# Two gate scales by two small packets and a product with ones, and a new order of the start, in a gated cross-attention and mixture-of-experts kernel

## The chip, the cores and the metric

The kernel runs on one core of one Trainium2 chip. The metric is the device time of one execution in microseconds, as the median of several runs. A profile of one execution goes with it; its times are counted from the start of its span.

## What is computed

The reference, cut to what matters:

```python
# x (32, 128, 128), ctx_1024 (32, 128, 128), itok (128,) in 0..31, g_xattn and g_ffn: one number each
x = x + tanh(g_xattn[0]) * einsum('bsd,sod->bso', layernorm(x), ctx_1024[itok])
x = x + tanh(g_ffn[0]) * ffn(layernorm(x))

def ffn(x):       # for each token
    shared = relu(xt @ sW1 + sb1) @ sW2 + sb2
    probs = softmax(xt @ router_W + router_b)          # 15 experts
    cw = top 3 of probs, the others zero
    h = relu(einsum('nd,edh->neh', xt, eW1) + eb1)
    routed = einsum('ned,ne->nd', einsum('neh,ehd->ned', h, eW2) + eb2, cw)
    return shared + routed
```

So there are 4096 tokens of width 128. Each position of the sequence is multiplied by the context matrix that `itok` names, scaled by the tanh of the first gate; then 16 small two-layer networks (15 experts and a shared one) are applied, scaled by the tanh of the second gate.

## The kernel before

The tokens are worked on in 8 chunks of 512 (16 positions by 32 batches). A chunk is laid out as 4 tiles of 128 tokens. For each chunk there are a first layer norm, the cross product with 16 picked context matrices, a second layer norm, the router with its gates, and then 16 steps, one for each network: `first(c, u)` makes a 128x512 tile in one of the banks `z`, VectorE and ScalarE turn it into `t`, `t_hi` and `t_lo`, and `second(c, u)` adds the result into `y_bank`. The norms, cross product and router of the later chunks are put between these steps by tables of step numbers (`AB_1`, `A_2`, ...). Every engine has its own program, written out by hand, and the engines meet at semaphores.

What the change touches is the start, before the first step:

- SP's queue issues half of chunk 0's x, the 32 context matrices in five pieces (8, 8, 8, 4 and 4 matrices, line 322), chunk 1's x, and then the weights and biases (lines 325 to 336). Behind them, on the same queue, stand `gather(1)` (16 transfers of one context matrix each for chunk 1, line 293), `write_gates(0)` (line 300), `load_x(2)`, `spread_gates(0)` (line 310, the gates of experts 4 and up of chunk 0, copied to all partitions through DRAM) and `gather(2)`.
- ScalarE's queue issues the indices `itok`, the other half of chunk 0's x, and the two scales, each broadcast to the 128 partitions of `scales_in` (lines 836 and 837).
- GpSimd makes the identity `ident`. TensorE waits for it and works through `keep_awake(24, y_bank)`, 24 transposes of the identity whose result nobody reads. Then it transposes the context matrices four at a time, `transpose_ctx(m)` for m = 0 to 7 (line 493), each group of four in a bank `z[m % 4]`. `CTX_GROUPS` says which piece a group needs: groups 0 and 1 the first piece, 2 and 3 the second, 4 and 5 the third, 6 the fourth, 7 the last.
- ScalarE copies the even groups from the bank to `ctxT` (line 959), VectorE the odd ones (line 1088); group 7 is shared, two matrices each. Groups 4 to 7 reuse banks, so they wait for the copies of groups 0 to 3.
- VectorE takes the statistics of chunk 0's x (`stats1`, `means1`), GpSimd makes the reciprocal root (`rsqrt1(0)`), and VectorE normalizes (`norm1_first`, line 1081) between its copies of groups 1 and 3. TensorE transposes the result (`transpose_xn(0)`, line 508) between groups 3 and 4, and ScalarE copies it to `xnT` (`copy_xnT(0)`, line 867). `x_first()` puts x itself through the identity into the banks in which the cross product is then summed (line 515).
- The tanh of the two scales is taken on ScalarE (line 986). When all nine copies of groups are done, VectorE picks and scales 10 matrices for chunk 0 (line 1285), ScalarE 6 (line 995), and `cross_first` multiplies with them (line 526).
- `keep_awake(12, y_bank)` stands ahead of `cross_first(0)`.

TensorE's order at the start:

```python
keep_awake(24, y_bank)
for m in range(0, 4):
    transpose_ctx(m)
transpose_xn(0)
for m in range(4, 6):
    transpose_ctx(m)
x_first()
for m in range(6, CTX_BANKS):
    transpose_ctx(m)
keep_awake(12, y_bank)
cross_first(0)
```

Of the kernel before, what the change touches and what calls it, by code (L numbers as in the profile page):

```python
# [8 lines left out]
ACT = mybir.ActivationFunctionType  # L9
# [6 lines left out]
def gated_moe_block(nc, x, itok, ctx_w, g_xattn, g_ffn, router_W, router_b, sW1, sb1, sW2, sb2,  # L16
# [14 lines left out]
    P = 128  # L31
# [5 lines left out]
    HALF = TOK // 2  # L37
# [68 lines left out]
    with ctx:  # L106
        def sb(name, shape, dt=F32):
            return ctx.enter_context(nc.sbuf_tensor(name, shape, dt))
# [4 lines left out]
        def sem(name):  # L113
            return ctx.enter_context(nc.semaphore(name))
# [7 lines left out]
        ident = sb("ident", [P, P])  # L122
# [24 lines left out]
        router_w = sb("router_w", [P, NE])  # L147
        router_bias = sb("router_bias", [P, E])
        idx_raw, idx_neg, idx = sb("idx_raw", [1, S], I32), sb("idx_neg", [1, S], I32), sb("idx", [1, S], I32)
        scales_in, scales = sb("scales_in", [P, 2]), sb("scales", [P, 2])  # L150
        b1rows, b2rows, off_rows = sb("b1rows", [NE, H]), sb("b2rows", [NE, D]), sb("off_rows", [3 * BLOCK, D], F32R)
        b1T, neg_b1T = sb("b1T", [P, NE]), sb("neg_b1T", [P, NE])
        off_b1 = sb("off_b1", [P, E, BLOCK])
# [25 lines left out]
        y_bank = ps("y_bank", [P, TOK])  # L179
# [15 lines left out]
        out_stored = [sem(f"out_stored{p}") for p in range(2)]  # L195

        (ident_made, neg_ident_made, zeros_set, fillers_set, selector_made, idx_step, idx_ready, router_padded, router_split,
         scales_ready) = (sem(n) for n in
            ("ident_made", "neg_ident_made", "zeros_set", "fillers_set", "selector_made", "idx_step", "idx_ready", "router_padded",
             "router_split", "scales_ready"))  # L200
        (ctx_transposed, ctx_copied_act, ctx_copied_dve, picked_act, picked_dve, w1_hi_made, w2_hi_made, w1_lo_summed, w1_lo_act,
         w1_lo_pool, w2_lo_summed, w2_lo_act, w2_lo_pool) = (sem(n) for n in
            ("ctx_transposed", "ctx_copied_act", "ctx_copied_dve", "picked_act", "picked_dve", "w1_hi_made", "w2_hi_made",
# [33 lines left out]
        CTX_BANKS = NMAT // TILES  # L237
# [136 lines left out]
        def _(pool):  # L374
            pool.memset(ident[:, :], 0.0).then_inc(ident_made, 1)
            pool.wait_ge(ident_made, 1)
            pool.affine_select(out=ident[:, :], in_=ident[:, :], compare_op=ALU.not_equal, fill=1.0,  # L377
                               base=0, pattern=[[-1, P]], channel_multiplier=1).then_inc(ident_made, 1)
            pool.wait_ge(ident_made, 2)
            pool.tensor_tensor(selector[:, :], ident[0:PARTS_ROWS, 0:NE], ident[0:PARTS_ROWS, 2 * BLOCK:PARTS_ROWS],  # L380
                               ALU.add).then_inc(selector_made, 1)
# [101 lines left out]
        def _(pe):  # L483
# [13 lines left out]
            def transpose_xn(c):  # L497
                if c == 0:
                    pe.wait_ge(xn_early, 1)
                elif c == 1:  # L500
                    pe.wait_ge(first_lo, 1)
                    pe.wait_ge(ln1_done, 2)
                else:
                    pe.wait_ge(x2_hi_made, c - 1)
                    pe.wait_ge(x2_lo_made, c - 1)
                    pe.wait_ge(ln1_done, 2 * c)
                for i in range(TILES):
                    mm = nc.tensor.transpose(flip_bank[:, i * P:(i + 1) * P], xn[:, i, :], ident[:, :])  # L508
                mm.then_inc(xn_transposed, 1)

            def x_first():

# [225 lines left out]
            def keep_awake(n, bank):  # L738

                for _ in range(n):  # L740
                    nc.tensor.transpose(bank[:, 0:P], ident[:, :], ident[:, :])  # L741
# [18 lines left out]
                                 start=False, stop=True).then_inc(w1_lo_summed, 1)  # L760

            pe.wait_ge(ident_made, 2)
            keep_awake(24, y_bank)
            for m in range(0, 4):
                transpose_ctx(m)
            transpose_xn(0)
            for m in range(4, 6):
                transpose_ctx(m)
            x_first()
            for m in range(6, CTX_BANKS):  # L770
                transpose_ctx(m)
            keep_awake(12, y_bank)
            cross_first(0)
            cross_first(1)
            sum_w1(0)
# [57 lines left out]
        def _(act):  # L833
            act.dma_start(idx_raw[:, :], itok.rearrange("(a n) -> a n", a=1)).then_inc(idx_loaded, 16)
            load_x(act, 0, (2, 3))
            act.dma_start(scales_in[:, 0:1], g_xattn.partition_broadcast(P)).then_inc(scales_loaded, 16)
            act.dma_start(scales_in[:, 1:2], g_ffn.partition_broadcast(P)).then_inc(scales_loaded, 16)

            def norm1(c, half):
                if half == 0:  # L840
# [20 lines left out]
            def copy_xnT(c):  # L861
                act.wait_ge(xn_transposed, c + 1)
                if c == 1:
                    act.wait_ge(first_cross, 2)
                if c > 1:
                    act.wait_ge(att_done, c - 1)
                nc.scalar.activation(xnT[:, :, :].rearrange("p i t -> p (i t)"), flip_bank[:, :], ACT.Copy)\
                  .then_inc(xnT_copied, 1)
# [103 lines left out]
            def hi_w2(a, b):  # L972
                act.wait_ge(w2_loaded[a // 8], 32 if a < 8 else 16)
                nc.scalar.activation(w2_hi[:, a:b, :].rearrange("p e h -> p (e h)"),
                                     w2_raw[:, a:b, :].rearrange("p e h -> p (e h)"), ACT.Copy).then_inc(w2_hi_made, 1)

            act.wait_ge(idx_ready, 1)
            at = nc.values_load_multi_w_load_instructions(
                idx[0:1, PICK_ACT:POS], engines=(act.engine,), min_val=0, max_val=NMAT - 1,
                skip_runtime_bounds_check_because="brought into range on the chip")[1]  # L980
            copy_ctx(0)
            copy_ctx(2)
            copy_xnT(0)
            copy_ctx(4)
            act.wait_ge(scales_loaded, 32)
            nc.scalar.activation(scales[:, :], scales_in[:, :], ACT.Tanh).then_inc(scales_ready, 1)
            copy_ctx(6)
            copy_ctx(7, 0, 2)
            act.wait_ge(scales_ready, 1)
            act.wait_ge(ctx_copied_act, CTX_COPIES_ACT)  # L990
            act.wait_ge(ctx_copied_dve, CTX_COPIES_DVE)
# [70 lines left out]
        def _(dve):  # L1062
# [210 lines left out]
            stats1(0)  # L1273
            means1(0)
            copy_ctx(1)
            norm1_first()
            copy_ctx(3)
            copy_ctx(5)
            copy_ctx(7, 2, 2)
            dve.wait_ge(scales_ready, 1)  # L1280
# [103 lines left out]
```

## Time and profile before

| | before |
|---|---|
| median of 3 runs | 242.97 us (242.94 to 243.0) |
| the profiled execution, its own time | 243.32 us |
| its span | 241.5 us |
| TensorE matmul busy | 231.0 us (96%) |
| VectorE busy | 180.3 us (75%) |
| GpSimd busy | 163.4 us (68%) |
| ScalarE busy | 140.7 us (58%) |

The span is the stretch from the first to the last recorded work of the profiled execution; 1.8 us of its own time lie around it. The busy time of an engine is the time in which it had an instruction in work, and says nothing of whether anyone waited for it. PE is TensorE's matmul, PEld its weight load, DVE VectorE, ACT ScalarE, POOL GpSimd; ACTq and SPq are the queues from which ScalarE and SP issue transfers.

### The profile page before, as it was taken

To read this page: it belongs to the slowest core of one execution; us is meant where nothing else is said; L and a number is where in the kernel's file an instruction comes from. 1 tells how busy PE (TensorE), PEld (TensorE's weight loads), DVE (VectorE), ACT (ScalarE), POOL (GpSimd) and SP (SyncE) were. 2 spreads that over 40 slices of the span, in tenths; PEclk is the share of its full clock that TensorE was granted. 3 is DMA by queue.
4 is the path that set the end of the run, shared out by engine and by line. 5 is a ranking of instruction groups with operands and counts; after the bars stand their busy time and mean duration, and the time that the engine had idled before them with its cause. 6 is when DMAs were issued, how large, how long until landed. Compare 5 with 4: busy or idle time off the path is not lost.

```text
span 241.5 us, 4832 instructions
## 1 busy us (share of the span) xinstructions
PE 231.0 (96%) x1356; PEld 186.4 (77%) x1356; DVE 180.3 (75%) x524; ACT 140.7 (58%) x270; POOL 163.4 (68%) x182
## 2 busy tenths in 40 slices
PE   7899996999999999999999999999999999999993
PEld 7767764788778887888788888888788878887881
DVE  4678797977879587977797687867797597845561
ACT  0587859466735883569437772677356645554441
POOL 5224876688985867596758866796469754897840
PEclk9999999999999999999999999999999999999999
DMA  6893398439873599359926951296019801790101
GB/s 191 271 325 114 103 339 285 118 103 304 288 250 97 143 384 340 117 134 391 320 68 197 406 191 58 86 359 262 0 51 320 332 1 49 266 387 3 45 0 43
DMA packets 30492, 46.73 MB, mean 194 GB/s; under 512 B 4329, under 2 KB 22794, under 8 KB 28418
## 3 DMA queue, kind: packets, MB, share of 16 engines
q1 hardware_dynamic: 29984, 46.17, 57.5%
q10 hardware_dynamic: 482, 0.26, 0.4%
q8 instruction: 11, 0.18, 0.3%
q14 instruction: 15, 0.12, 0.2%
HBM read 36.73 MB, written 2.34 MB: 162 GB/s over the span
## 4 chain that ended last, share of the span: by engine, by line
PE 69%; SPq 10%; DVE 8%; DMA 5%; issue 4%; ACT 2%; POOL 1%; DVEq 0%; ACTq 0%; POOLq 0%
PE z L630 9%; PE y_bank L662 9%; PE y_bank L660 9%; PE y_bank L661 9%; PE z L632 9%; PE z L631 9%; SPq L293 8%; DMA gates_all<-in_ctx 3%; PE att_bank L546 2%; DVE t_all L1240 2%; DMA gates_all<-gates_scratch 2%; PE att_bank L606 1%; PE small_bank L692 1%; PE flip_bank L508 1%; PE z L493 1%
## 5 line engine op out<-in xcount | busy, mean ns | idle before, releaser
L449 POOL TENSOR_TENSOR t_lo<-t_all,t_hi 128x512 fp32r<-128x512 f32 x97 | 127.0, 1322 | 44.2 <-ACT t_hi L953 43.8
L953 ACT ACTIVATE t_hi<-t_all 128x512 fp32r<-128x512 f32 x128 | 79.0, 627 | 66.2 <-DVE t_all L1240 64.9
L1240 DVE SCALAR_TENSOR_TENSOR t_all<-z,neg_b1T,gates_all 128x512 f32<-128x512 f32 x120 | 87.8, 743 | 34.2 <-PE z L632 29.2
L630 PE MATMUL z<-x_hi,w_hi 128*128 128x512 f32 x126 | 52.7, 418 | 0.0
L660 PE MATMUL y_bank<-t_hi,w_hi 128*128 128x512 f32 x128 | 50.2, 392 | 0.0
L662 PE MATMUL y_bank<-t_lo,w_hi 128*128 128x512 f32 x128 | 50.1, 392 | 0.0
L661 PE MATMUL y_bank<-t_hi,w_lo 128*128 128x512 f32 x128 | 49.9, 389 | 0.0
L632 PE MATMUL z<-x_hi,w_lo 128*128 128x512 f32 x126 | 49.3, 391 | 0.0
L631 PE MATMUL z<-x_lo,w_hi 128*128 128x512 f32 x126 | 49.2, 390 | 0.0
L1249 DVE TENSOR_TENSOR t_lo<-t_all,t_hi 128x512 fp32r<-128x512 f32 x31 | 26.7, 862 | 5.9 <-ACT t_hi L953 5.8
L662 PEld LDWEIGHTS y_bank<-t_lo,w_hi 128*128 128x128 f32 x128 | 24.0, 188 | 5.4
L661 PEld LDWEIGHTS y_bank<-t_hi,w_lo 128*128 128x128 f32 x128 | 24.1, 188 | 5.3
L660 PEld LDWEIGHTS y_bank<-t_hi,w_hi 128*128 128x128 f32 x128 | 24.0, 188 | 5.0
L630 PEld LDWEIGHTS z<-x_hi,w_hi 128*128 128x128 f32 x126 | 23.7, 188 | 5.2 <-issue 1.9
L632 PEld LDWEIGHTS z<-x_hi,w_lo 128*128 128x128 f32 x126 | 23.6, 188 | 5.2
L631 PEld LDWEIGHTS z<-x_lo,w_hi 128*128 128x128 f32 x126 | 23.8, 189 | 3.5
L857 ACT ACTIVATE xn<-x_sb,shift,rstd 128x128 f32<-128x128 f32 x28 | 12.2, 483 | 6.5 <-POOL shift L430 6.5
L845 ACT ACTIVATE xn<-x_sb,shift,rstd 128x128 f32<-128x128 f32 x28 | 12.1, 483 | 0.2 <-POOL shift L410 0.2
L741 PE MATMUL y_bank<-ident 128*128 128x128 f32 x39 | 7.3, 363 | 1.5 <-POOL ident L377 1.5
L403 POOL TENSOR_TENSOR rstd<-var_eps,minus_half 128x4 f32<-128x4 f32 x8 | 8.3, 1040 | 0.7
L1067 DVE BATCH_NORM_STATS2 bn<-x_sb 128x6 f32<-128x128 f32 x32 | 6.9, 277 | 1.4 <-DMA x_sb<-in_x 1.4
L741 PEld LDWEIGHTS y_bank<-ident 128*128 128x128 f32 x39 | 6.7, 192 | 1.5 <-POOL ident L377 1.5
(172 smaller groups left out, 261.5 us busy)
## 6 DMA issues: line engine op xcount, KB each, us to landing
gates_all<-gates_scratch SPq DMA_DIRECT2D x16, 1024.0 KB, 7.0
ctx_of_pos<-ctxT SPq DMA_DIRECT2D x112, 64.0 KB, 2.4
gates_all<-gates_scratch SPq DMA_DIRECT2D x14, 512.0 KB, 4.6
gates_all<-gates_scratch SPq DMA_DIRECT2D x8, 768.0 KB, 8.6
x_sb<-in_x SPq DMA_DIRECT2D x30, 64.0 KB, 2.1
out_dram<-out_sb SPq DMA_DIRECT2D x30, 64.0 KB, 1.7
gates_all<-in_ctx SPq DMA_DIRECT2D x3, 512.0 KB, 6.4
gates_all<-in_ctx SPq DMA_DIRECT2D x2, 256.0 KB, 8.2
```

The lines of the kernel that those rows point to most:

```text
L293: sp.dma_start(ctx_of_pos[c % 2][:, n, :], ctxT[:, bass.ds(at[n - own[0]], 1), :].rearrange("p a o -> p (a o)"))\
L449: pool.tensor_tensor(t_lo[n][:, :], t[n], t_hi[n][:, :].bitcast(F32), ALU.subtract).then_inc(t_lo_made_pool, 1)
L630: nc.tensor.matmul(zu, w1_hi[:, u, :], x2_hi[p][:, :], start=True, stop=False)
L631: nc.tensor.matmul(zu, w1_hi[:, u, :], x2_lo[p][:, :], start=False, stop=False)
L632: nc.tensor.matmul(zu, w1_lo[:, u, :], x2_hi[p][:, :], start=False, stop=True).then_inc(z_done, 1)
L660: nc.tensor.matmul(y_bank[:, :], w2_hi[:, u, :], t_hi[n][:, :], start=c == 0 and u == 0, stop=False)
L661: nc.tensor.matmul(y_bank[:, :], w2_lo[:, u, :], t_hi[n][:, :], start=False, stop=False)
L662: mm = nc.tensor.matmul(y_bank[:, :], w2_hi[:, u, :], t_lo[n][:, :], start=False, stop=ends)
L741: nc.tensor.transpose(bank[:, 0:P], ident[:, :], ident[:, :])
L953: nc.scalar.activation(t_hi[n][:, :], t[n], ACT.Copy).then_inc(t_hi_made, 1)
L1240: nc.vector.scalar_tensor_tensor(t[n], z[u % Z_BANKS][:, :], neg_b1T[:, u:u + 1], gates_all[:, u - 1, :], ALU.max, ALU.mult).then_inc(t_re ...
L1249: nc.vector.tensor_tensor(t_lo[n][:, :], t[n], t_hi[n][:, :].bitcast(F32), ALU.subtract).then_inc(t_lo_made_dve, 1)
```

## The change

- The two scales are loaded to one partition (`scales_in` becomes 1x2), each as a single number, in the place of the two broadcasts. GpSimd fills a row of 128 ones (`ones_row`). TensorE multiplies the row of ones with the two numbers behind `transpose_ctx(3)`, which gives them on all partitions of `y_bank`; ScalarE takes the tanh from there.
- ScalarE gets a small copy of two columns of the identity into a tile that nobody reads (`awake`), ahead of its wait for the indices. The function table is loaded ahead of the first such instruction.
- TensorE's order becomes: `keep_awake(19)`, groups 0 to 3, the product with ones, groups 4 to 6, chunk 0's normalized x, group 7, `x_first()`, a wait for the tanh, `keep_awake(4)`, `cross_first(0)`.
- ScalarE copies `xnT` behind its last copy of a group, where before it was between groups 2 and 4.
- VectorE copies group 3 ahead of `norm1_first`, where before it was behind it.

```diff
-        scales_in, scales = sb("scales_in", [P, 2]), sb("scales", [P, 2])
+        scales_in, ones_row, scales = sb("scales_in", [1, 2]), sb("ones_row", [1, P]), sb("scales", [P, 2])
+        awake = sb("awake", [P, 2])
...
@@ GpSimd
                                base=0, pattern=[[-1, P]], channel_multiplier=1).then_inc(ident_made, 1)
+            pool.memset(ones_row[:, :], 1.0).then_inc(ones_set, 1)
             pool.wait_ge(ident_made, 2)
@@ TensorE
+            def spread_scales():
+
+                pe.wait_ge(ones_set, 1)
+                pe.wait_ge(scales_loaded, 32)
+                nc.tensor.matmul(y_bank[:, HALF:HALF + 2], ones_row[:, :], scales_in[:, :], start=True, stop=True)\
+                  .then_inc(scales_spread, 1)
...
             pe.wait_ge(ident_made, 2)
-            keep_awake(24, y_bank)
+            keep_awake(19, y_bank)
             for m in range(0, 4):
                 transpose_ctx(m)
+            spread_scales()
+            for m in range(4, 7):
+                transpose_ctx(m)
             transpose_xn(0)
-            for m in range(4, 6):
+            for m in range(7, CTX_BANKS):
                 transpose_ctx(m)
             x_first()
-            for m in range(6, CTX_BANKS):
-                transpose_ctx(m)
-            keep_awake(12, y_bank)
+            pe.wait_ge(scales_ready, 1)
+            keep_awake(4, y_bank)
             cross_first(0)
@@ ScalarE
-            act.dma_start(scales_in[:, 0:1], g_xattn.partition_broadcast(P)).then_inc(scales_loaded, 16)
-            act.dma_start(scales_in[:, 1:2], g_ffn.partition_broadcast(P)).then_inc(scales_loaded, 16)
+            act.dma_start(scales_in[:, 0:1], g_xattn.rearrange("(a n) -> a n", a=1)).then_inc(scales_loaded, 16)
+            act.dma_start(scales_in[:, 1:2], g_ffn.rearrange("(a n) -> a n", a=1)).then_inc(scales_loaded, 16)
...
+            act.wait_ge(ident_made, 2)
+            nc.scalar.activation(awake[:, :], ident[:, 0:2], ACT.Copy).then_inc(act_awake, 1)
             act.wait_ge(idx_ready, 1)
...
             copy_ctx(0)
             copy_ctx(2)
-            copy_xnT(0)
             copy_ctx(4)
-            act.wait_ge(scales_loaded, 32)
-            nc.scalar.activation(scales[:, :], scales_in[:, :], ACT.Tanh).then_inc(scales_ready, 1)
+            act.wait_ge(scales_spread, 1)
+            nc.scalar.activation(scales[:, :], y_bank[:, HALF:HALF + 2], ACT.Tanh).then_inc(scales_ready, 1)
             copy_ctx(6)
             copy_ctx(7, 0, 2)
+            copy_xnT(0)
@@ VectorE
             copy_ctx(1)
+            copy_ctx(3)
             norm1_first()
-            copy_ctx(3)
             copy_ctx(5)
```

## Rows read from the trace of the kernel before

**Rows 1.** The chain that ended last, where the copies of groups end: start us, us, what.

```profile
12.50 0.91 ACT ctxT L959 x2
```

**Rows 2.** Three stretches: us, length, busy us of each engine (instructions), PEclk, DMA share, GB/s.

```profile
4.00:5.50 1.50, 1.50 (x9) 1.50 (x8) 0.29 (x1) 0.00 (x0) 0.22 (x1) 1.00 1.04 378
5.50:8.00 2.50, 2.31 (x15) 2.07 (x13) 1.40 (x9) 1.87 (x2) 0.86 (x2) 1.00 0.62 190
8.00:9.50 1.50, 0.94 (x8) 0.86 (x8) 1.50 (x5) 0.26 (x2) 0.42 (x1) 1.00 0.94 349
```

**Rows 3.** ScalarE's DMA queue, 5.5 to 8.0, then 8.0 to 9.5: packets, MB, share.

```profile
q10 hardware_dynamic: 149, 0.00, 3.0%
...
q10 hardware_dynamic: 115, 0.00, 4.1%
```

**Rows 4.** Transfers, single ones: size, us from issue to landing.

```profile
gates_all<-in_ctx SPq DMA_DIRECT2D x1, 256.0 KB, 8.6
...
scales_in<-in_g_ffn ACTq DMA_DIRECT2D x1, 0.5 KB, 7.5
...
gates_all<-gates_scratch SPq DMA_DIRECT2D x1, 1024.0 KB, 4.3
```

**Rows 5.** SP's queue in order of time, 3.5 to 31 us: start us, us, what.

```profile
3.52 0.60 SPq L322 DMA_DIRECT2D gates_all<-in_ctx  x1
...
7.59 1.36 SPq L327 DMA_DIRECT2D router_w<-in_L_ffn_router_W  x1
8.99 0.45 SPq L328 DMA_DIRECT2D router_bias<-in_L_ffn_router_b  x1
...
11.38 1.77 SPq L334 DMA_DIRECT2D w_raw<-in_L_ffn_sW  x1
...
15.89 10.97 SPq L293 DMA_DIRECT2D ctx_of_pos<-ctxT  x16
...
29.74 1.30 SPq L310 DMA_DIRECT2D gates_all<-gates_scratch  x3
```

**Rows 6.** TensorE in order of time: start us, us, what [idle before <-releaser].

```profile
1.52 5.38 PE L741 MATMUL y_bank<-ident 128*128 128x128 f32 x24 [1.52 <-POOL ident L377]
6.69 1.11 PE L493 MATMUL z<-ident,gates_all 128*128 128x128 f32 x8
8.55 1.09 PE L493 MATMUL z<-ident,gates_all 128*128 128x128 f32 x8 [0.75 <-DMA gates_all<-in_ctx]
...
11.86 1.04 PE L493 MATMUL z<-ident,gates_all 128*128 128x128 f32 x8
...
37.92 0.63 PE L566 MATMUL flip_bank<-ident,xn 128*128 128x128 f32 x4 [1.79 <-ACT xn L857]
```

**Rows 7.** ScalarE and its queue in order of time.

```profile
2.60 0.45 ACTq L837 DMA_DIRECT2D scales_in<-in_g_ffn  x1
5.89 1.28 ACT L959 ACT_TABLE_LOAD   x1 [5.89 <-issue]
7.41 0.60 ACT L959 ACTIVATE ctxT<-z 128x512 f32<-128x512 f32 x1 [0.23 <-PE z L493]
...
10.32 0.60 ACT L867 ACTIVATE xnT<-flip_bank 128x512 f32<-128x512 f32 x1 [0.47 <-PE flip_bank L508]
```

**Rows 8.** VectorE in order of time.

```profile
2.15 1.27 DVE L1262 TENSOR_SCALAR idx_neg<-idx_raw 1x128 int32<-1x128 int32 x1 [2.15 <-DMA idx_raw<-in_itok_S]
...
8.46 1.11 DVE L1081 TENSOR_SCALAR xn<-x_sb,mean_var,rstd 128x128 f32<-128x128 f32 x4
9.69 0.69 DVE L1088 COPY ctxT<-z 128x512 f32<-128x512 f32 x1
...
13.62 2.05 DVE L1285 TENSOR_SCALAR ctx_of_pos<-ctxT,scales 128x128 f32 x10 [0.26 <-ACT ctxT L959]
...
34.17 0.75 DVE L1240 SCALAR_TENSOR_TENSOR t_all<-z,neg_b1T,gates_all 128x512 f32<-128x512 f32 x1
...
39.84 0.69 DVE L1153 TENSOR_TENSOR x_lo<-flip_bank,x_hi 128x512 fp32r<-128x512 f32 x1 [0.52 <-ACT x_hi L886]
```

More of the change, by code:

```diff
@@ L197, in gated_moe_block @@
         (ident_made, neg_ident_made, zeros_set, fillers_set, selector_made, idx_step, idx_ready, router_padded, router_split,
-         scales_ready) = (sem(n) for n in
+         scales_ready, ones_set, scales_spread, act_awake) = (sem(n) for n in
             ("ident_made", "neg_ident_made", "zeros_set", "fillers_set", "selector_made", "idx_step", "idx_ready", "router_padded",
-             "router_split", "scales_ready"))
+             "router_split", "scales_ready", "ones_set", "scales_spread", "act_awake"))
         (ctx_transposed, ctx_copied_act, ctx_copied_dve, picked_act, picked_dve, w1_hi_made, w2_hi_made, w1_lo_summed, w1_lo_act,
```

## The prediction, made before the change was run

> **What bounds the kernel now.** I read the page first (TensorE is busy nearly all the time), then the chain that ended last, then each engine in order of time over the first 35 us, then the DMA queues by stretch. The change touches only the first 14 us. There TensorE is busy, but much of it is keep-awake work that nobody reads, so its busy share says nothing; what counts is which wait ends last.
>
> The chain goes back from VectorE's first pick at 13.62 to ScalarE's two last copies of groups, 12.50 to 13.41 [rows 1, 8], and from them to TensorE's transposes of groups 6 and 7, 11.86 to 12.90 [rows 6]. Those are close behind their data: the last piece was issued at 3.52 and took 8.6 us, so it landed at 12.12 [rows 4, 5]. Earlier, groups 2 and 3 begin at 8.55 after 0.75 us of waiting for the second piece [rows 6]. So the start goes at the pace at which the context matrices land.
>
> That pace has a hole. From 4.0 to 5.5 us the transfers move 378 GB/s with the 16 DMA engines fully busy; from 5.5 to 8.0 only 190 GB/s at a share of 0.62; from 8.0 to 9.5 again 349 GB/s [rows 2]. Nothing was missing in the queue: all five pieces were issued by 4.12. What is new in the hole is ScalarE's queue, which works through the broadcasts of the scales: 149 packets of almost no bytes that hold the engines for 3.0% of the time [rows 3].
>
> **The change, part by part.**
>
> 1. *Two packets instead of two broadcasts.* The busy time of the small packets is tiny: 3.0% of 2.5 us and 4.1% of 1.5 us, 0.14 us in all [rows 3]. That is the lower bound of what they cost. The upper bound is the whole hole: 190 GB/s over 2.5 us would take 1.26 us at 378 GB/s, so 1.24 us. Which of the two? For the upper one speaks that the rate falls as the small packets come. Against it, 115 more of them run from 8.0 to 9.5 (77 per us, against 60 per us in the hole) and the rate there is 349 GB/s, 92% of full [rows 2, 3]. So a small packet does not cost a fixed time; it may cost much only while reads answer slowly. I take 1.0 us, nearer the upper bound, since no other work enters or leaves at these two edges; I keep 0.1 and 1.24 as the ends.
>
> The Trainium skill, "DMA: Bandwidth & Descriptors", section "Queues, rings and completion order", says that each DMA engine takes turns between the queues that have work, packet by packet; by it every large packet in the hole waits for a small one, and the sum would be that of the upper bound. The same page, "Why small descriptors are slow", gives a packet about 3 cycles of overhead, by which 256 packets cost nothing one could see and the sum would be that of the lower bound. The trace has evidence for each: a hole with small packets in it, and a full rate with more of them. The second is rival A below, in rows.
>
> 2. *When the two numbers land.* Before, the second broadcast was issued at 2.60 and took 7.5 us, to 10.1 [rows 4, 7]. The nearest single small transfer is that of the indices, on the same queue and issued first: its reader starts at 2.15 [rows 8]. As the third and fourth of that queue the new ones should land between 3 and 6 us. Their reader, the product, stands behind group 3, at 9.5 or with faster transfers at 8.2. Hidden, unless they take as long as the broadcasts did; then TensorE waits until 10.1, with groups 4 to 7 and xn behind it.
>
> 3. *The product, the row of ones, the tanh.* Not in this trace. The nearest is a transpose of 128 columns, 0.14 us each (1.11 for 8) [rows 6]; two columns can't be more. It falls into TensorE's wait for the third piece: nothing. If that wait is gone it costs 0.1 us. The ones are one more short GpSimd instruction, which TensorE does not wait for at the beginning. The tanh keeps its place between copies.
>
> 4. *The table.* Its load, 5.89 to 7.17, ends 0.23 us before ScalarE's first copy, which waits for TensorE [rows 7]. Now it begins when the queue has issued, after 3.05, and ends near 4.4. Since `keep_awake(19)` is 5 short of 24, 5 x 0.22 = 1.1 us [rows 6], group 0 is transposed from 5.6 instead of 6.7. Without the early load the load's end at 7.17 would be 0.5 us behind group 0's transposes; with it nothing is late. Nobody profits either: groups 2 and 3 wait for their piece. Worth nothing by itself.
>
> 5. *TensorE's order.* In the last of its transposes TensorE is 0.18 us behind the landing of the last piece (group 7 starts half way through 11.86 to 12.90, at about 12.3, against 12.12) [rows 4 to 6]. Now `x_first()` is behind group 7, so group 7 begins when its piece is there: 0.18 us gained. It must not wait for chunk 0's x, which now stands ahead of it: VectorE copies group 3 (0.69) and normalizes (1.11) [rows 8], with group 3 ready at 9.6 this ends at 11.4, its four transposes at 11.9. With unchanged transfers that fits before 12.12 by 0.2 us; with earlier ones both ends move, and the norm's by as much as group 3's. `x_first()` takes the place of 8 keep-awakes (8 x 0.12 = 1.0 us), and TensorE reaches `cross_first` before the picks do. Its new wait for the tanh, with the 4 keep-awakes and `cross_first` behind it, ends long before: the tanh is taken two copies ahead of the last one.
>
> 6. *The copy of xnT* (0.60) [rows 7] now lies between ScalarE's last copy and its picks. Before, 0.2 us of waiting lay there; so ScalarE's six picks shift by 0.1 to 0.3 us against the copies. VectorE's ten are not behind it, end at 13.62 + 2.05 = 15.67 [rows 8] and were the later ones by some tenths. Cost: 0.1 us of what is gained.
>
> The sum at the picks: 1.0 + 0.18 - 0.1 = 1.1 us earlier.
>
> **What of it reaches the end.** SP's queue is issue-bound here: `gather(1)` runs from 15.89 for 10.97 us, and its waits are long fulfilled, so it does not start earlier because the picks do. Behind it stands `spread_gates(0)` at 29.74, whose first transfer lands 4.3 us later, at 34.04; VectorE uses it at 34.17 [rows 4, 5, 8]. So from there VectorE's work can come only 0.13 us earlier if SP stays. At 39.84 it waited 0.52 us for chunk 1 (through ScalarE) [rows 8], and TensorE had waited 1.79 us for the same chunk at 37.92 [rows 6]. That chain moves with the start, so 0.13 + 0.52 = 0.65 us pass through with SP as it is. But SP's queue shows two issues of 1.36 and 1.77 us among those of 0.45 [rows 5]: 2.2 us in which it was held up. If the transfers drain earlier, part of that goes, at most the 1.0 us of part 1, and all of SP's later work is earlier. Between 0.65 and 1.1 I take 0.8 us. Later the chain runs through DVE, SP and TensorE one after the other and I find nothing that would take it back.
>
> **Forecast.** 0.8 us less. Against the profiled execution's own time, 243.32, that is 242.5; that execution lies 0.35 above the median of the runs, 242.97, so the median becomes 242.2. Its own range is 241.7 (the whole 1.24) to 242.5.
>
> **The rivals.** No change under 0.2% (0.49 us) can be told from none here.
>
> - *A: the small packets were not what made the hole.* For: 77 of them per us beside 349 GB/s. Then 0.1 of part 1 and 0.18 - 0.1 of the order remain: 0.1 to 0.3 us, 242.8.
> - *B: TensorE's clock (slower).* At the start a keep-awake takes 0.22 us, from 6.69 on a transpose 0.14 [rows 6]: the lower and the higher of its two levels, although the column PEclk reads 1.00 [rows 2]. It rises after work without a pause from 1.52. The change takes 5 keep-awakes away, so TensorE works to about 7.1, then pauses up to 1.4 us before the second piece; more pauses follow. If the level is not reached or falls, 24 transposes of groups 2 to 7 and four of xn cost about 0.1 us more each, of which the waits hide some: 1.5 us, 244.5. It decides if transposes from 8.5 on take 0.2 us each. Against: after the pause of 1.79 us at 37.92 four transposes take 0.63 us together, the higher level, and the rise at 6.7 lies before the new pause.
> - *C: the two numbers land late,* at 10.1 as before. Then 16 transposes of groups and 4 of xn stand behind 10.1, and at 0.12 us each they end at 12.6 to 12.8, against 12.9 before: whatever the transfers gain is lost, and the time is that of A. Only a landing after 10.4 makes it slower.
> - *D: the transfers are faster, but SP's queue is not,* and of the 0.52 us at 39.84 only a part is to be had, since VectorE's own work fills the time: 0.13 + 0.26 = 0.4 us, 242.6.
>
> **Chances.** Forecast 0.50; A 0.23; C 0.04; D 0.10; B 0.08; other losses, such as group 7 held up by the later norm, 0.05. Faster by over 0.2%: the forecast and a little of D, 0.52. Within: A, C and most of D, 0.35. Slower: B and the other losses, 0.13. The range that leaves out 2 in 10 reaches from 241.6 over A to 243.0.
>
> **What would show each step.** Between 5.5 and 8.0 us the rate should be over 300 GB/s; groups 2 and 3 start before 7.8; the last piece lands near 11.1; VectorE's first pick is near 12.5; the table load begins before 3.5; TensorE does not pause ahead of the product; SP starts `gather(1)` before 15.5. If the hole stays with two packets, part 1 is wrong and the time is that of A. If VectorE waits at 34 us for its gates, the gain is lost on SP's queue. Transposes of 0.2 us after 8.5 would be B.

## The result, and the profile after

The changed kernel takes 241.85 us (median of 22 runs, 240.19 to 244.19); the kernel before, run in turns with it, 243.3 us (22 runs, 242.44 to 247.28). The ratio is 0.9922, 95% interval 0.9898 to 0.9946: 1.9 us less, between 1.3 and 2.5. The ratio is taken over the executions within 1.5% of the fastest of their kernel, while the medians, which lie 1.45 us apart, are over all of them. The forecast was 0.8 us. The sign was right, but the gain is more than twice the forecast. That 241.85 lies inside the forecast range is partly luck: the forecast started from 242.97 for the kernel before, and in this series that kernel took 243.3, so 0.8 us less would have been 242.5. The profiled execution after took 240.81 us with a span of 239.0 us, 2.5 us less than the one before (243.32 and 241.5).

The three stretches of the start, columns as in [rows 2]:

```profile
4.00:5.50 1.50, 1.50 (x9) 1.42 (x7) 0.11 (x1) 0.24 (x2) 0.38 (x1) 1.00 0.99 358
5.50:8.00 2.50, 2.50 (x16) 2.32 (x15) 1.50 (x9) 0.60 (x1) 1.16 (x2) 1.00 1.01 398
8.00:9.50 1.50, 1.50 (x14) 1.31 (x13) 1.32 (x4) 0.69 (x2) 0.12 (x1) 1.00 1.07 376
```

The hole of [rows 2] is gone: 398 GB/s where there were 190. ScalarE's queue has 2 packets left in it, against 149 [rows 3]; and the last piece of the context, issued at 3.52 as before, lands 6.6 us later and not 8.6 [rows 4]. Both, from the DMA view of 5.5 to 8.0 us and of that one issue:

```profile
q10 hardware_dynamic: 2, 0.00, 0.0%
...
gates_all<-in_ctx SPq DMA_DIRECT2D x1, 256.0 KB, 6.6
```

TensorE in order of time, the counterpart of [rows 6]:

```profile
5.68 2.79 PE L495 MATMUL z<-ident,gates_all 128*128 128x128 f32 x16
8.40 0.38 PE L517 MATMUL y_bank<-scales_in,ones_row 1*128 1x2 f32 x2
8.71 1.53 PE L495 MATMUL z<-ident,gates_all 128*128 128x128 f32 x12
10.28 0.65 PE L510 MATMUL flip_bank<-ident,xn 128*128 128x128 f32 x4
10.77 0.60 PE L495 MATMUL z<-ident,gates_all 128*128 128x128 f32 x4
11.21 0.60 PE L524 MATMUL att_bank<-x_sb,ident 128*128 128x256 f32 x2
...
36.35 0.63 PE L575 MATMUL flip_bank<-ident,xn 128*128 128x128 f32 x4 [1.73 <-ACT xn L868]
```

Groups 0 to 3 (16 transposes) run without a pause, the product stands where it was put and waits for nothing, and from there to group 7 TensorE has no waits. Group 7 begins at 10.77; its piece has been there since 10.1 (3.52 + 6.6), so it is no longer the transfers that end last. Right ahead of it stand xn's transposes at 10.28, and there two things end together: TensorE's group 6 at 10.24 and VectorE's norm at 10.23. ScalarE, VectorE and SP's queue, counterparts of [rows 7, 8, 5]:

```profile
2.75 1.28 ACT L990 ACT_TABLE_LOAD   x1 [2.75 <-issue]
4.04 0.20 ACT L990 ACTIVATE awake<-ident 128x2 f32<-128x2 f32 x1
...
11.41 0.41 ACT L970 ACTIVATE ctxT<-z 128x256 f32<-128x256 f32 x1 [0.53 <-PE z L495]
11.70 0.59 ACT L878 ACTIVATE xnT<-flip_bank 128x512 f32<-128x512 f32 x1
12.17 0.98 ACT L1009 ACTIVATE ctx_of_pos<-ctxT,scales 128x128 f32 x3
```

```profile
9.12 1.11 DVE L1095 TENSOR_SCALAR xn<-x_sb,mean_var,rstd 128x128 f32<-128x128 f32 x4
12.10 2.05 DVE L1299 TENSOR_SCALAR ctx_of_pos<-ctxT,scales 128x128 f32 x10 [0.26 <-DVE ctxT L1102]
...
32.60 0.75 DVE L1254 SCALAR_TENSOR_TENSOR t_all<-z,neg_b1T,gates_all 128x512 f32<-128x512 f32 x1
...
38.27 0.69 DVE L1167 TENSOR_TENSOR x_lo<-flip_bank,x_hi 128x512 fp32r<-128x512 f32 x1 [0.53 <-ACT x_hi L897]
```

```profile
7.18 0.56 SPq L328 DMA_DIRECT2D router_w<-in_L_ffn_router_W  x1
...
10.16 0.97 SPq L335 DMA_DIRECT2D w_raw<-in_L_ffn_sW  x1
...
13.88 11.29 SPq L294 DMA_DIRECT2D ctx_of_pos<-ctxT  x16
25.22 0.63 SPq L301 DMA_DIRECT2D gates_scratch<-gatesT  x1
25.89 1.73 SPq L272 DMA_DIRECT2D x_sb<-in_x  x4
27.74 1.30 SPq L311 DMA_DIRECT2D gates_all<-gates_scratch  x3
```

What the reader is to see is how far each place moved:

| place | before | after | moved |
|---|---|---|---|
| the last piece lands | 12.12 | 10.1 | -2.0 |
| VectorE's first pick | 13.62 | 12.10 | -1.5 |
| SP's first issue of `gather(1)` | 15.89 | 13.88 | -2.0 |
| SP's first issue of `spread_gates(0)` | 29.74 | 27.74 | -2.0 |
| VectorE's step with expert 4's gates | 34.17 | 32.60 | -1.6 |
| VectorE at chunk 1's `x_lo` | 39.84 | 38.27 | -1.6 |
| VectorE's last output, first half | 237.67 | 235.17 | -2.5 |

The waits of 0.52 and 1.79 us on chunk 1 that I meant to use up are still there, with 0.53 and 1.73 us: the whole pipeline moved, and nothing was squeezed between fixed ends. The last 0.9 us of the profiled 2.5 come between 50 and 85 us. I take them for a matter of the single execution, which is not shown: with nearly the same start (`late_table` below) the lead shrank instead, from 1.8 to 1.2 us at expert 4's step, where VectorE waited 0.56 us for its gates, and from 1.2 to 0.6 between 50 and 85 us. What is to be explained is the 1.6 us that chunk 0 has at its end, which lie inside the interval of the ratio, and not the 2.5 of this one pair.

### The profile page after: what moved, and what is told of

Read it like the earlier page. It is cut to its first block, busy times and chain, and to the rows that moved or that the text cites. A ratio compares the mean times of both kernels' runs of the same rounds, so it can differ in the third digit from the quotient of the medians.

```text
span 239.0 us, 4813 instructions
## 1 busy us (share of the span) xinstructions
PE 230.0 (96%) x1345; PEld 185.5 (78%) x1345; DVE 179.8 (75%) x524; ACT 140.7 (59%) x271; POOL 164.0 (69%) x183
## 4 chain that ended last, share of the span: by engine, by line
PE 59%; SPq 10%; POOL 8%; issue 8%; DVE 7%; ACT 3%; DMA 2%; DVEq 0%; POOLq 0%; ACTq 0%
SPq L294 8%; PE z L639 8%; PE y_bank L669 8%; PE y_bank L671 8%; PE y_bank L670 8%; PE z L641 7%; PE z L640 7%; POOL t_lo L451 5%; DVE t_all L1254 3%; PE y_bank L750 2%; PE z L495 2%; DMA gates_all<-gates_scratch 2%; PE att_bank L555 1%; POOL rstd L428 1%; PE att_bank L615 1%
## 5 line engine op out<-in xcount | busy, mean ns | idle before, releaser
L405 POOL TENSOR_TENSOR rstd<-var_eps,minus_half 128x4 f32<-128x4 f32 x8 | 8.3, 1039 | 0.7
L428 POOL TENSOR_TENSOR rstd<-var_eps,minus_half 128x4 f32<-128x4 f32 x7 | 7.8, 1117 | 0.6
L928 ACT ACTIVATE y_sb<-y_bank 128x512 f32<-128x512 f32 x7 | 4.2, 598 | 6.1 <-PE y_bank L671 6.1
```

## The experiments

All were run in turns with the kernel before, whose median was 243.74 us in the first set, 243.93 in the second and 243.97 in the third. A hundredth of ratio is 2.4 us. The last column is from each kernel's profile: when SP issues the write of chunk 0's gates, `write_gates(0)`, which is one place where two chains meet, SP's queue and the engines' work on chunk 0; before it is 26.91.

| kernel | ratio | 95% interval | median, us | `write_gates(0)` |
|---|---|---|---|---|
| changed kernel | 0.9922 | 0.9898 to 0.9946 | 241.85 | 25.22 |
| `packets_alone` | 0.9979 | 0.995 to 1.0009 | 242.97 | 26.30 |
| `order_alone` | 1.0004 | 0.9973 to 1.0035 | 243.55 | 26.75 |
| `sp_held` | 1.002 | 0.9989 to 1.0051 | 244.0 | 27.07 |
| `packets_norm` | 0.9886 | 0.9853 to 0.9919 | 241.43 | 25.25 |
| `extra_one_act` | 1.0002 | 0.9957 to 1.0046 | 244.37 | 27.18 |
| `extra_two_sp` | 0.9944 | 0.9899 to 0.9988 | 242.66 | 25.98 |
| `awake24` | 0.9942 | 0.9911 to 0.9972 | 241.71 | 24.85 |
| `wait_filled` | 0.9919 | 0.9878 to 0.996 | 242.16 | 25.05 |
| `late_table` | 0.9919 | 0.9875 to 0.9963 | 242.21 | 24.87 |
| `regs_early` | 0.9919 | 0.9878 to 0.996 | 242.56 | 25.66 |
| `regs_fill` | 0.9945 | 0.9911 to 0.9978 | 242.33 | 25.37 |

**The packets without the new order.** The kernel before, with the two packets, the product and the tanh from its bank; TensorE's, ScalarE's and VectorE's order, the table load and the 24 and 12 keep-awakes stay.

```diff
-            act.dma_start(scales_in[:, 0:1], g_xattn.partition_broadcast(P)).then_inc(scales_loaded, 16)
+            act.dma_start(scales_in[:, 0:1], g_xattn.rearrange("(a n) -> a n", a=1)).then_inc(scales_loaded, 16)
...
             for m in range(0, 4):
                 transpose_ctx(m)
+            spread_scales()
             transpose_xn(0)
```

> The kernel before with only the two scales loaded as single numbers, spread by the product with ones behind group 3, and the tanh taken from the bank; order, keep-awakes and table load as before. Theory 1 (the broadcasts' small packets made the hole): between 5.5 and 8.0 us the transfers move over 350 GB/s, gather(1) starts near 13.9 instead of 15.9, and most of the gain is here: 1.7 to 2.3 us under the kernel before. Rival (the gain comes from the order of the start and the early table load): the rate may rise, but the time falls by less than 0.7 us.

The ratio is 0.9979, 0.5 us less and not told from nothing, where I had expected 1.7 to 2.3 us. Yet the hole is gone and SP's queue is early. TensorE and SP in order of time:

```profile
8.37 0.38 PE L516 MATMUL y_bank<-scales_in,ones_row 1*128 1x2 f32 x2
9.68 0.65 PE L509 MATMUL flip_bank<-ident,xn 128*128 128x128 f32 x4 [0.93 <-DVE xn L1091]
10.17 1.04 PE L494 MATMUL z<-ident,gates_all 128*128 128x128 f32 x8
...
11.90 1.04 PE L494 MATMUL z<-ident,gates_all 128*128 128x128 f32 x8
```

```profile
13.82 11.14 SPq L293 DMA_DIRECT2D ctx_of_pos<-ctxT  x16
26.30 0.39 SPq L300 DMA_DIRECT2D gates_scratch<-gatesT  x1
```

TensorE is done with group 3 at 8.4 and then waits 0.93 us for xn, which stands ahead of groups 4 to 7 in its order. Groups 6 and 7 run at 11.90, where they ran before (11.86, [rows 6]), although their pieces are there 2 us earlier. SP issues `gather(1)` 2.07 us earlier and is done with it at 24.96, but then stands 1.3 us ahead of `write_gates(0)`, because chunk 0's gates are not there. ScalarE's copy that makes them, here, then in the kernel before and after the change:

```profile
25.69 0.59 ACT L916 ACTIVATE gatesT<-att_bank 16x512 f32<-16x512 f32 x1
```

```profile
25.63 0.59 ACT L906 ACTIVATE gatesT<-att_bank 16x512 f32<-16x512 f32 x1
```

```profile
24.11 0.59 ACT L917 ACTIVATE gatesT<-att_bank 16x512 f32<-16x512 f32 x1
```

Here the gates are ready at 26.28 and the write goes out at 26.30: the start sets it. Before, they were ready at 26.22 and SP was done with `gather(1)` only at 26.86, with the write at 26.91: SP set it. After the change the gates are ready at 24.70, SP is done at 25.17, and the write is at 25.22.

**The new order without the packets.** The changed kernel with both broadcasts back, and the tanh from them.

```diff
-            spread_scales()
...
-            act.dma_start(scales_in[:, 0:1], g_xattn.rearrange("(a n) -> a n", a=1)).then_inc(scales_loaded, 16)
+            act.dma_start(scales_in[:, 0:1], g_xattn.partition_broadcast(P)).then_inc(scales_loaded, 16)
```

> The changed kernel with the two broadcasts put back (tanh from the loaded tile, no product); the new order, 19 and 4 keep-awakes and the early table load stay. Theory 1: the hole from 5.5 to 8.0 us is back at about 190 GB/s, and the kernel is within 0.3 us of the one before, since groups 2 to 7 wait for their pieces again. Rival: 1 us or more faster than before. If a lower TensorE clock belongs to fewer keep-awakes, it shows here too, as runs 2 us slower.

The ratio is 1.0004 (0.9973 to 1.0035): the order alone is worth nothing that can be told. The hole is back, with 203 GB/s from 5.5 to 8.0, and TensorE waits for the second piece. In this one profiled execution its clock fell there. Two stretches, and TensorE in order of time:

```profile
5.50:8.00 2.50, 1.09 (x8) 0.86 (x8) 1.95 (x9) 0.60 (x1) 0.88 (x2) 1.00 0.63 203
...
8.50:11.50 3.00, 2.98 (x14) 2.98 (x15) 0.98 (x3) 0.72 (x2) 0.00 (x0) 0.50 1.05 345
```

```profile
5.83 1.09 PE L494 MATMUL z<-ident,gates_all 128*128 128x128 f32 x8 [0.35 <-DMA gates_all<-in_ctx]
8.52 3.98 PE L494 MATMUL z<-ident,gates_all 128*128 128x128 f32 x20 [1.60 <-DMA gates_all<-in_ctx]
```

This is rival B, seen as it was described: after a pause of 1.60 us the granted clock is 0.50 from 8.5 to 11.5 (1.2 instead of 2.4 GHz), and 20 transposes take 3.98 us, 0.20 each instead of 0.14. With the two packets that pause does not exist.

**SP held back.** The changed kernel, with `gather(1)` waiting for an event of chunk 0 that comes at 15.8 us.

```diff
                 if c == 1:
                     sp.wait_ge(ctx_copied_act, CTX_COPIES_ACT)
                     sp.wait_ge(ctx_copied_dve, CTX_COPIES_DVE)
+                    sp.wait_ge(first_var_eps, 2)
```

> The changed kernel, but gather(1) on SP's queue also waits for the second half's variance of chunk 0, which is there at about 15.9, when gather(1) started before the change. Theory 2 (a part of the gain comes through SP's queue, which starts gather(1) 2.0 us earlier): the time is 0.8 to 1.2 us above that of the changed kernel, and the shift of the first steps of chunk 1 is at most 1.5 us. Rival (the start's own shift of 1.5 us and later luck make the gain): less than 0.3 us above it.

The ratio is 1.002 (0.9989 to 1.0051): with SP's queue where it was before, nothing is left of the gain, although chunk 0 starts 1.8 us earlier. That is 2.4 us above the changed kernel, twice the most that I had expected. SP, TensorE and VectorE in order of time, then two stretches:

```profile
15.83 11.19 SPq L295 DMA_DIRECT2D ctx_of_pos<-ctxT  x16
27.07 0.63 SPq L302 DMA_DIRECT2D gates_scratch<-gatesT  x1
```

```profile
26.13 0.40 PE L642 MATMUL z<-x_hi,w_lo 128*128 128x512 f32 x1
28.45 1.72 PE L556 MATMUL small_bank<-ctx_of_pos,xnT 128*32 128x128 f32 x32 [1.92 <-issue]
```

```profile
35.11 0.75 DVE L1255 SCALAR_TENSOR_TENSOR t_all<-z,neg_b1T,gates_all 128x512 f32<-128x512 f32 x1 [0.93 <-DMA gates_all<-gates_scratch]
```

```profile
27.00:28.00 1.00, 0.00 (x0) 0.00 (x0) 1.00 (x2) 0.96 (x2) 0.77 (x2) 1.00 0.45 131
...
29.00:32.00 3.00, 3.00 (x29) 2.23 (x21) 1.75 (x4) 1.15 (x2) 1.28 (x2) 0.50 0.75 227
```

TensorE stands still for 1.92 us ahead of chunk 1's cross product, which needs what `gather(1)` brings; it begins at 28.45, before at 28.27. The profile puts the wait down to nothing ("issue"); that it is the gather is read from where it ends, 1.43 us behind SP's last issue of it (27.02), as in `regs_early` (1.43) and `extra_one_act` (1.40). At 35.11 VectorE waits 0.93 us for the gates of experts 4 and up, which follow on the same queue: it is 0.9 us later there than in the kernel before. Here too the clock falls after the pause, and 32 products take 1.72 us, where after the change they take 1.08. But the fall is not what takes the gain back: the three executions of this kernel at a mean granted clock of 1.00 took 243.4 to 244.3 us.

**Only the norm's place.** `packets_alone`, with one thing moved: xn's transposes behind group 6, and to match it the copy of xnT last and group 3's copy ahead of the norm. `x_first()` stays ahead of group 6, the keep-awakes stay 24 and 12, no early table load.

```diff
             spread_scales()
-            transpose_xn(0)
             for m in range(4, 6):
                 transpose_ctx(m)
             x_first()
-            for m in range(6, CTX_BANKS):
-                transpose_ctx(m)
+            transpose_ctx(6)
+            transpose_xn(0)
+            transpose_ctx(7)
             pe.wait_ge(scales_ready, 1)
             keep_awake(12, y_bank)
```

> Compared with the kernel that has the packets and the product alone, this one changes where chunk 0's xn stands and nothing else: its four transposes behind the seventh group of the context instead of ahead of the fifth, xnT's copy last, the fourth context copy ahead of the norm. x_first's eight transposes stay between the sixth and seventh groups; the keep-awake matmuls are 24 and 12 as before, and no early table load. Theory (xn ahead of group 5, waiting 0.93 us for the norm, was what kept the packets' gain from the picks): PE's transposes have no pause, the picks start about 12.4, chunk 0 runs 1.2 to 1.5 us earlier, gather(1) at about 13.9; the time falls to within 0.5 us of the changed kernel's, ratio about 0.993. Rival (x_first's place, or the fewer keep-awakes, is as needed): the picks no earlier than 13.2, ratio 0.996 to 0.998, as with the packets alone.

The ratio is 0.9886 (0.9853 to 0.9919), no less than the change. TensorE:

```profile
8.62 1.09 PE L494 MATMUL z<-ident,gates_all 128*128 128x128 f32 x8
9.55 0.60 PE L523 MATMUL att_bank<-x_sb,ident 128*128 128x256 f32 x2
9.98 0.59 PE L523 MATMUL small_bank<-x_sb,ident 128*128 128x256 f32 x2
10.42 0.60 PE L494 MATMUL z<-ident,gates_all 128*128 128x128 f32 x4
10.85 0.60 PE L509 MATMUL flip_bank<-ident,xn 128*128 128x128 f32 x4
11.29 0.60 PE L494 MATMUL z<-ident,gates_all 128*128 128x128 f32 x4
```

No pause, and VectorE's first pick at 12.62, 1.0 us earlier than before; I had expected 12.4. Of the new order, the place of xn, with the two copies that were moved to match it, is the part that counts; the place of `x_first()`, the fewer keep-awakes and the table load can't be told from nothing. Its interval overlaps the changed kernel's, and the two were not run in turns, so I do not call it faster.

**How few broadcasts make the hole.** The changed kernel with one broadcast on ScalarE's queue that nobody reads.

```diff
+            act.dma_start(unread[:, 0:1], g_xattn.partition_broadcast(P)).then_inc(unread_loaded, 16)
```

> The changed kernel with one more transfer, which nobody reads: one scale broadcast to 128 partitions, issued on ScalarE's queue behind the two packets. Theory T (small packets of one queue take turns with the large ones of the other, and each turn costs while the reads are slow): half as many small packets, so about half a hole: 270 to 330 GB/s between 5.5 and 8.0 us instead of 398, and gather(1) about 0.8 to 1.2 us later than in the changed kernel (14.7 to 15.1). Rival F (only a second broadcast, or something else of the old start, opens the hole): 370 GB/s or more and gather(1) near 13.9.

One broadcast takes back the gain, as far as eight executions tell: 1.0002 (0.9957 to 1.0046). The last piece takes 8.7 us to land, against 8.6 with two. The stretches:

```profile
5.50:8.00 2.50, 2.46 (x16) 2.13 (x15) 1.50 (x9) 0.60 (x1) 1.16 (x2) 1.00 0.79 286
8.00:9.50 1.50, 0.78 (x7) 0.52 (x5) 1.32 (x4) 0.60 (x1) 0.13 (x1) 1.00 0.69 210
```

I had expected half a hole. It is nearly the same loss spread wider: (398 - 286) x 2.5 + (376 - 210) x 1.5 = 529, against (398 - 190) x 2.5 + (376 - 349) x 1.5 = 561 in the kernel before (GB/s times us, so 0.53 and 0.56 MB). TensorE waits 1.26 us for the third piece, at 10.04.

**The same packets on the other queue.** The changed kernel with both broadcasts, unread, on SP's queue behind the five context pieces.

```diff
+            sp.dma_start(unread[:, 0:1], g_xattn.partition_broadcast(P)).then_inc(unread_loaded, 16)
+            sp.dma_start(unread[:, 1:2], g_ffn.partition_broadcast(P)).then_inc(unread_loaded, 16)
```

> The changed kernel with two more transfers, which nobody reads: both scales broadcast to 128 partitions, 256 small packets as before the change, but issued on SP's queue behind the context matrices. Theory T (the turns between two queues make the hole): no hole, over 360 GB/s between 5.5 and 8.0 us, and the last context piece lands as in the changed kernel. Rival S (256 small reads of one address are slow wherever they stand): a stretch of 1 us or more under 250 GB/s where they run, and what stands behind them, chunk 1's x and the weights, lands later.

```profile
5.50:8.00 2.50, 2.50 (x18) 2.19 (x16) 1.85 (x9) 0.86 (x2) 1.13 (x2) 1.00 0.97 384
8.00:9.50 1.50, 1.50 (x14) 1.42 (x13) 1.33 (x4) 0.77 (x2) 0.16 (x1) 1.00 0.65 223
```

The context is not touched (the last piece lands 6.0 us after its issue). When their turn comes, they cost about (376 - 223) x 1.5 / 376 = 0.6 us of one stretch, an estimate. SP issues `gather(1)` at 14.79, 0.9 us later than the changed kernel. That is not the packets' doing: the two extra issues stand at 4.30 and 4.79 on SP's queue, and the issue behind them is 1.1 us later already (5.27 against 4.19), before the packets run. The ratio is 0.9944 (0.9899 to 0.9988), not told from the changed kernel's. So 256 small packets in a second queue beside the context cost up to 2.0 us at its last landing; in line behind it, 0.6 us of the transfers that follow. The latter comes to 38 ns a packet, with 16 packets for each of the 16 engines, an estimate too. That is more than their busy time, which by [rows 3] is 8 ns a packet (3.0% of 2.5 us on 16 engines, for 149). The Trainium skill, "DMA: Bandwidth & Descriptors", section "Why small descriptors are slow", puts the overhead of a packet at about 3 cycles, by which, as an estimate, none of this would be seen; the measurement decides.

**TensorE's clock.** The changed kernel with 24 keep-awakes at the start, as before the change; and the changed kernel with 14 more in TensorE's pause near 40 us.

```diff
-            keep_awake(19, y_bank)
+            keep_awake(24, y_bank)
```

> The changed kernel with 24 keep-awakes at the start, as before. Theory 3 (the runs near 243 us, whose mean granted clock is 0.99, come from too little TensorE work at the start): no run with a clock under 0.995, and the median is near 240.8, that of the changed kernel's runs at a full clock, or 0.3 us over it, as groups 0 and 1 come later. Rival (the clock falls whatever the number of keep-awakes): a third of the runs is again near 243 at 0.99.

```diff
+                    keep_awake(14, flip_bank)
```

> The changed kernel with 14 keep-awakes (about 1.6 us) into the bank that the next transposes use, in chunk 0's step 8, where TensorE otherwise waits 1.7 us for chunk 1's second norm. Theory 4 (the runs near 243 us are those in which the granted clock falls to 0.5 some us after this pause): no fall between 38 and 46 us, nearly all runs between 240.2 and 241.5, the median 0.7 to 1.3 us under that of the changed kernel. Rival (the fall has other grounds, or the filling delays the transposes): falls stay, or the median is not lower.

Neither is told from the changed kernel (0.9942, 0.9911 to 0.9972; 0.9919, 0.9878 to 0.996), and both expectations of a higher clock missed. What they were meant to catch is real. Of the changed kernel's 22 executions, 14 had a mean granted clock of 0.995 or more and 12 of these took 240.2 to 241.9 us; the other 8 had 0.989 to 0.993 and took 242.4 to 244.2. But neither edit ended them: with 24 keep-awakes 3 of 12 executions still had 0.981 to 0.992, with the pause filled 4 of 12 had 0.988 to 0.993. Where the clock falls in those is open.

**The table load.** The changed kernel without the small ScalarE instruction, so that the load is drawn by the first copy.

```diff
-            act.wait_ge(ident_made, 2)
-            nc.scalar.activation(awake[:, :], ident[:, 0:2], ACT.Copy).then_inc(act_awake, 1)
```

> The changed kernel without the small early instruction of ScalarE, so that the function table is loaded at its first copy of a group, as before the change; 19 keep-awakes stay. The prediction's part 4: the load ends near 7.1, group 0's copy comes up to 0.5 us later, and nothing waits for it: within 0.3 us of the changed kernel. Rival, with the second piece now landing near 7 us and groups 4 to 6 following at once: copies of groups 0 and 2 are late, groups 4 to 6 wait for their banks, and the kernel is 0.3 to 0.8 us slower.

Ratio 0.9919 (0.9875 to 0.9963), as with it. In its profile the load runs from 5.59 to 6.87 and the first copy at 6.89; the product starts at 8.13, no later than with the early load.

**A version to beat both.** SP's registers for `gather(1)` are loaded ahead of the w2 loads and not behind them; `regs_fill` has the 14 keep-awakes too.

```diff
+            sp.wait_ge(idx_ready, 1)
+            picked = picks(1)
             sp.dma_start(w2_raw[:, 0, :], sW2).then_inc(w2_loaded[0], 16)
...
-            sp.wait_ge(idx_ready, 1)
-            gather(1)
+            gather(1, at=picked)
```

> The changed kernel with one thing moved: SyncE loads the registers for gather(1) before it issues the two w2 loads instead of behind them, so that they run while the queue holds SyncE up (the issues behind it took 0.97 and 0.80 us). Theory (after the change the end still follows SyncE's gather(1), or at least its gates): the first piece of gather(1) is issued at about 13.2 instead of 13.88, and the time falls by 0.3 to 0.6 us more, ratio about 0.990. Rival (the picks of chunk 0 at 12.1 and the engines behind them are the limit now, and SyncE is early enough): gather(1) earlier, the time the same as the changed kernel's, ratio about 0.992. A second rival: the register loads wait for the indices, which come too late at that place, so that the w2 loads and gather(1) are both no earlier.

> The kernel with the early register loads, and 14 keep-awake matmuls in TensorE's pause ahead of the flips of step 8, to see what the two edits that aim at different places give together. If the fall of the granted clock in that pause is what costs the slower third of executions, the executions with a mean clock under 0.993 disappear here and the median is about 1 us below the changed kernel's, ratio 0.986 to 0.988. If the falls come elsewhere too, as the earlier kernel with that filling suggests, the ratio is that of the early register loads alone, 0.990 to 0.992.

`regs_early` gives 0.9919 (0.9878 to 0.996) and `regs_fill` 0.9945 (0.9911 to 0.9978): no gain over the changed kernel, where I had expected 0.3 to 0.6 us from the first. SP of `regs_early`:

```profile
13.24 12.37 SPq L293 DMA_DIRECT2D ctx_of_pos<-ctxT  x16
25.66 0.63 SPq L305 DMA_DIRECT2D gates_scratch<-gatesT  x1
```

The gather starts 0.64 us earlier and ends 0.4 us later: its 16 issues take 12.37 us instead of 11.29, with the second 1.85 us behind the first, where it is 0.72 after the change. What holds SP there was not followed up.

## Why the prediction was right, and where not

- *Part 1, the packets.* The mechanism holds, and rival A does not: the rate in the hole doubles with the packets alone (404 GB/s). The small packets cost next to nothing in their own time and more than the whole hole through where they stand. The Trainium skill, "DMA: Bandwidth & Descriptors", section "Queues, rings and completion order", has the engines take turns between queues packet by packet; that the same packets do no harm to the context from SP's own queue (384 GB/s) and stop it from ScalarE's agrees with it. But "I take 1.0 us" was too little: the last piece lands 2.0 us earlier. Even the upper bound of 1.24 was none, because it counted the loss of 5.5 to 8.0 us alone. The transfers are also faster from 8.0 to 9.5 (376 against 349 GB/s) and from 2.0 to 4.0 (229 against 206, though there single executions of other kernels without broadcasts read 193 to 224). `order_alone`'s last piece took 7.8 us, so the two broadcasts cost 1.2 to 2.0 us at the last landing, by one execution each.
- *My argument against the upper bound was wrong.* From 8.0 to 9.5 us 115 small packets run beside 349 GB/s, which I held against it. With one broadcast the rate there is 210 GB/s with 60 of them. So how much a small packet stops varies several times over, and a stretch in which many do no harm does not acquit them in another. What makes the difference is open.
- *Parts 2 and 4* hold. The scales are there when the product comes at 8.40, it waits for nothing, and the early table load (2.75, forecast after 3.05) is worth nothing. *Part 3* has the product too small: from its start to the next transpose TensorE spends 0.31 us (8.40 to 8.71), not 0.1. It cost nothing at the picks all the same, as VectorE's norm ends only at 10.23. *Part 6*'s cost of 0.1 us does not show: ScalarE's six picks end at 14.02, ahead of VectorE's ten at 14.15.
- *Part 5, the order.* "0.18 us gained" was the wrong sum. I worked it out with the transfers as they were, where it is indeed nothing (`order_alone`, 1.0004), and added it to part 1. The two are not terms of a sum: with early pieces the old order lets xn's wait of 0.93 us and `x_first()` stand ahead of groups 6 and 7, which stay at 11.9. Packets alone -0.5 us, order alone +0.1, both -1.9.
- *The sum at the picks* was 1.1 us; measured 1.5.
- *The step that failed* is the pass-through, on top of part 1's 1.0 us that measured 2.0: "If the transfers drain earlier, part of that goes, at most the 1.0 us of part 1", and from it "Between 0.65 and 1.1 I take 0.8 us". SP's queue came 2.0 us earlier, not at most 1.0: its two long issues shrank from 1.36 and 1.77 us to 0.56 and 0.97, 1.6 us together, and the other 0.4 us was gained ahead of the first of them (7.18 against 7.59). And the 0.65 us that were to pass through with SP unmoved did not: in `sp_held` none do. With the packets alone, SP early and chunk 0 not, next to nothing came through either: the gain needs both chains. `write_gates(0)` goes out at the later of two, SP's end of `gather(1)` and ScalarE's copy of the gates: 26.86 and 26.22 before, 25.17 and 24.70 after, 27.02 and 24.43 with SP held, 24.96 and 26.28 with the packets alone, 24.93 and 25.23 in `packets_norm`. The write moved by -1.7, +0.2, -0.6 and -1.7 us against the kernel before, and the ratios say -1.9, +0.5, -0.5 and -2.8. Of the twelve kernels of the table, eleven have the shift of their write inside the interval of their ratio; `packets_norm` lies 0.3 us outside. The intervals are 1.2 to 2.2 us wide and each write is from one execution, so this is an agreement and does not single the write out: the start of chunk 1's cross product, another event that needs both chains, agrees in ten of the twelve. That the gain needs both chains is shown by `packets_alone` and `sp_held`; that they meet at this write is argued. Part of the sum could have been made from the trace before, had I looked for how long ahead of SP the gates are ready (0.64 us).
- *Rival B* is real as a mechanism and was not the outcome. It appears where TensorE pauses (1.60 us in `order_alone`, 1.92 in `sp_held`), and the change, which removes the pauses of the start, removes its occasion there.

## What to carry to other kernels

Ask of a small transfer in how many packets it comes and beside which queue, not how many bytes: one 128-way broadcast of one number, on a second queue beside a stream that everything waits for, cost this kernel its whole 1.9 us. Where two edits act on the same wait, do not add them up: find an event that needs both (here SP's write of the gates agrees best), and write its time as the later of the two. A reserve seen in a wait downstream (0.52 us at 39.84) is no bound for what gets through, if what sets that wait moves too.

## What was not expected of the hardware

- A single broadcast (128 packets) lowers the rate as much, in the sum, as two (0.53 against 0.56 MB not moved up to 9.5 us), only later and longer; the last piece lands as late (8.7 against 8.6 us from its issue).
- SP's issues take longer when the transfers ahead of them drain slowly: the issues of the router's weights and of the first part of w2 take 0.56 and 0.97 us when the context drains quickly, 1.36 and 1.77 with the hole, and the second takes 2.61 with one broadcast.
- The granted clock falls to 0.50 after some pauses of 1.6 to 1.9 us and not after others like them: after 1.73 us at 36 us, four transposes still take 0.63 us together, and after 1.70 us in `extra_two_sp` the 32 products of chunk 1 take 1.08 us, against 1.72 after 1.92 us in `sp_held`. What decides is open.
